# Counting the degrees of a graph: ten matmuls by a column of ones, or a sum on VectorE and two

## The chip, the cores and the metric

The kernel is one launch on one core of a Trainium2 chip. The metric is the device time of that launch in microseconds, as the median of several runs. One further run was taken by the hardware profiler, and the rows below are from it.

## The reference, cut to what matters

A layer of a network on a graph of 1250 nodes (padded to 1280) and 20,000 edges. The input is normalised, and three things are added to it: a graph convolution, a linear attention ("mixing") and, after a second norm, a mixture of eight experts with a shared one. The change touches the graph convolution alone:

```
row, col = edges and one self edge for each node
h    = xn @ W.T + b                                  # 1250 x 1024
deg  = zeros(nodes).at[row].add(1.0)                 # how many edges leave a node
norm = deg ** -0.5 at row  *  deg ** -0.5 at col
out  = segment_sum(norm * h[col], row)
```

The kernel has the edges as a matrix of counts A (1280 x 1280: how often each edge is in the list, with the self edges), so deg is the row sum of A, and out is D A D h with D the diagonal of deg ** -0.5.

## The kernel before

It runs phase by phase: the keys and values of the mixing; the matrix M of the mixing and the counts A; then `features_and_aggregate`, where the change is; then mixing, shared expert and routing; then the experts. Each phase ends with all engines meeting, after which GpSimd clears the phase's semaphores. Products are made of float32 split into a high part (`_hi`, the type float32r that TensorE multiplies) and the rest (`_lo`): `mm3` (L113) is three matmuls, lo by hi, hi by lo and hi by hi (L115, L116, L117).

`features_and_aggregate` works on ten tiles of 128 nodes, in two loops. In the first, TensorE makes for each tile t `features` (48 matmuls of 512 columns: two halves of the output, eight slices of the contraction, three parts each, into `ph`), and then `degree`: ten matmuls by `ones`, a tile of 128x2, one for each block of 128x128 counts in `deg_at`, added into `pdeg`. The block is the stationary operand: its 128 rows (L1032, then L1038 for j = 1 to 9) are summed over the partitions, so the result has one degree for each node of the tile. If `wide` is above 0 (more than 4095 counts in some block of rows) a low part of the counts, `at_lo`, is added too; here it isn't, and that branch is skipped.

VectorE waits for `deg_mm`, copies the degree out of PSUM (L992), ScalarE takes the root (L968), VectorE finishes it (`inverse_root`, L104 to L110) and copies it to `dinv` (L996). Then it adds the bias to both halves of the features (L1001), ScalarE scales them to `hs_hi` (L973), and VectorE makes `hs_lo` (L1006). `hold` (L77) is a wait with a one-element instruction behind it.

SyncE issues the loads in one written order: xT of tile 0, the counts `deg_at` of tile 0, xT of tile 1, the bias, and then for each tile, after waits, the next counts and the next xT. `deg_at` has one buffer, so its next load waits for `deg_mm`. After the loop come the first counts for the aggregation (`at_hi`), x, xT for the next phase and the matrix M.

In the second loop TensorE multiplies, for each tile, the ten blocks of counts by `hs_lo` and `hs_hi` (`aggregate`, L1070 and L1076) into `pagg`, and VectorE adds the result to x1 (L1017). The tenth block of the first of these needs `hs_lo` of the last tile.

Of the kernel before, what the change touches and what calls it, by code (L numbers as in the profile page):

```python
# [6 lines left out]
F32 = mybir.dt.float32  # L7
F32R = mybir.dt.float32r
# [4 lines left out]
ALU = mybir.AluOpType  # L13
ACT = mybir.ActivationFunctionType
AX = mybir.AxisListType.X
# [5 lines left out]
T = 128  # L21
NT = N // T
# [5 lines left out]
class Phase(ExitStack):  # L28
# [5 lines left out]
    def sem(self, name):  # L34
        self.sems.append(self.nc.alloc_semaphore(name))
        return self.sems[-1]
# [21 lines left out]
def hold(carrier, sem, value):  # L58


    carrier.eng.wait_ge(sem, value)
    if not isinstance(value, int):
        return carrier.issue()
# [793 lines left out]
def wide_counts(eng, scr):  # L857

    return eng.value_load(scr["wide"][0:1, 0:1], min_val=0, max_val=1)
# [14 lines left out]
def features_and_aggregate(nc, io, scr):  # L874

    with Phase(nc) as ctx:
        sb = lambda n, s, d: ctx.enter_context(nc.sbuf_tensor(n, s, d))
# [6 lines left out]
        bias, h_b = sb("p4_bias", [T, D], F32), sb("p4_h_b", [T, D], F32)  # L884
        x1 = sb("p4_x1", [T, 2, D], F32)
        ones = sb("p4_ones", [T, 2], F32R)
        small, dinv = sb("p4_small", [T, 8], F32), sb("p4_dinv", [T, NT], F32)
        hs_hi, hs_lo = sb("p4_hs_hi", [T, NT, D], F32R), sb("p4_hs_lo", [T, NT, D], F32R)
        ph = [ps(f"p4_h{b}", [T, HALF]) for b in range(4)]
# [14 lines left out]
        @block.sync  # L904
        def _(sp):
            wide = wide_counts(sp, scr)

            def loads(t, b):
                load_tile(sp, xT_hi[:, b, :].bitcast(F32), scr["xT_hi"], t, x_in[b])
                load_tile(sp, xT_lo[:, b, :].bitcast(F32), scr["xT_lo"], t, x_in[b])  # L910

            def load_degree(t):
                load_tile(sp, deg_at[:, :].bitcast(F32), scr["AT_hi"], t, deg_in)
                with sp.If(wide > 0):
                    load_tile(sp, at_lo[:, :].bitcast(F32), scr["AT_lo"], t, deg_lo_in)

            loads(0, 0)
            load_degree(0)
            loads(1, 1)
            sp.dma_start(bias[:, :], io["gb"].to_broadcast([T, D])).then_inc(bias_in, 16)  # L920
            sp.wait_ge(deg_mm, 1)
            load_degree(1)
            with sp.Fori(1, NT // 2) as i:
                for b in range(2):
                    t = 2 * i + b
                    sp.wait_ge(h_mm, 2 * (t - 1))
                    loads(t, b)
                    sp.wait_ge(deg_mm, t)
                    load_degree(t)

            def load_counts(t):
                load_tile(sp, at_hi[:, t % 2, :].bitcast(F32), scr["AT_hi"], t, at_in[t % 2])

            def load_x(t):
                load_piece(sp, x1[:, t % 2, :], x_dram, t, x1_in[t % 2])

            for t in range(2):
                load_counts(t)
                load_x(t)
            for b in range(2):  # L940
                sp.wait_ge(h_mm, 2 * (NT - 2 + b) + 2)
                load_tile(sp, xT_hi[:, b, :].bitcast(F32), scr["xT_hi"], b, scr["xT_first"][b])
                load_tile(sp, xT_lo[:, b, :].bitcast(F32), scr["xT_lo"], b, scr["xT_first"][b])
            for c in range(C):
                sp.dma_start(w_raw[:, c, :], scr["M"][c, :, :]).then_inc(scr["m_in"][c], 16)
            sp.wait_ge(deg_mm, NT)
            for t in range(NT):
                with sp.If(wide > 0):
                    if t:
                        sp.wait_ge(agg_mm, 2 * t)  # L950
                    load_tile(sp, at_lo[:, :].bitcast(F32), scr["AT_lo"], t, at_lo_in)
                if t + 2 < NT:
                    sp.wait_ge(agg_mm, 2 * t + 2)
                    load_counts(t + 2)
                sp.wait_ge(agg_added, 2 * t + 2)
                sp.dma_start(scr["x1"][t, :, :], x1[:, t % 2, :]).then_inc(x1_out[t], 16)
                if t + 2 < NT:
                    sp.wait_ge(x1_out[t], 16)
                    load_x(t + 2)
        @block.scalar  # L960
        def _(act):
            carrier = Carrier(nc, scr, act, "scalar")
            for c in range(C):
                split(nc, act, None, w_raw[:, c, :], w_hi[:, c, :], None, w_in[c], 16, w_hi_done, None, c)

            def root(t):
                hold(carrier, deg_ready, t + 2)
                nc.scalar.activation(small[:, 1:2], small[:, 0:1], ACT.Sqrt).then_inc(root_ready, 1)  # L968

            def tile(t):  # L970
                for h in range(2):
                    hold(carrier, hb_done, 2 * t + h + 5)
                    nc.scalar.activation(hs_hi[:, bass.ds(t, 1), h * HALF:(h + 1) * HALF].rearrange("p o n -> p (o n)"),  # L973
                                         h_b[:, h * HALF:(h + 1) * HALF], ACT.Copy, scale=dinv[:, bass.ds(t, 1)]).then_inc(hi_done, 1)

            with act.Fori(0, NT) as t:
                root(t)
                tile(t)
            act.wait_ge(h_mm, 2 * NT)
            for c in range(C):  # L980
                split(nc, act, None, w_raw[:, c, :], w_hi[:, c, :], None, scr["m_in"][c], 16, m_hi_done, None, c)

        @block.vector
        def _(dve):
            nc.vector.memset(ones[:, :].bitcast(F32), 1.0).then_inc(ones_ready, 1)
            for c in range(C):
                split(nc, None, dve, w_raw[:, c, :], w_hi[:, c, :], w_lo[:, c, :], None, 0, w_hi_done, w_lo_done, c)
            dve.wait_ge(bias_in, 16)

            def tile(t, b):  # L990
                dve.wait_ge(deg_mm, t + 1)
                nc.vector.tensor_copy(small[:, 0:1], pdeg[:, 0:1]).then_inc(deg_ready, 1)  # L992
                dve.wait_ge(root_ready, t + 1)
                inverse_root(nc, dve, small, step, 4 * t)
                dve.wait_ge(step, 4 * t + 4)
                nc.vector.tensor_copy(dinv[:, bass.ds(t, 1)], small[:, 6:7]).then_inc(dinv_ready, 1)  # L996
                dve.wait_ge(dinv_ready, t + 1)
                for h in range(2):
                    at = slice(h * HALF, (h + 1) * HALF)
                    dve.wait_ge(h_mm, 2 * t + h + 1)  # L1000
                    nc.vector.tensor_tensor(h_b[:, at], ph[2 * b + h][:, :], bias[:, at], ALU.add).then_inc(hb_done, 1)  # L1001
                for h in range(2):
                    at = slice(h * HALF, (h + 1) * HALF)
                    dve.wait_ge(hi_done, 2 * t + h + 1)
                    flat = lambda x: x[:, bass.ds(t, 1), at].rearrange("p o n -> p (o n)")
                    nc.vector.scalar_tensor_tensor(flat(hs_lo), h_b[:, at], dinv[:, bass.ds(t, 1)], flat(hs_hi).bitcast(F32), ALU.mult, ALU.subtract).then_inc(lo_done, 1)  # L1006

            with dve.Fori(0, NT // 2) as i:
                for b in range(2):
                    tile(2 * i + b, b)  # L1010

            for t in range(NT):
                dve.wait_ge(x1_in[t % 2], 16 * (t // 2) + 16)
                for h in range(2):
                    at = slice(h * HALF, (h + 1) * HALF)
                    dve.wait_ge(agg_mm, 2 * t + h + 1)
                    nc.vector.scalar_tensor_tensor(x1[:, t % 2, at], pagg[h][:, :], dinv[:, t:t + 1], x1[:, t % 2, at], ALU.mult, ALU.add).then_inc(agg_added, 1)  # L1017
                if t < C:
                    split(nc, None, dve, w_raw[:, t, :], w_hi[:, t, :], w_lo[:, t, :], None, 0, m_hi_done, m_lo_done, t)

        @block.tensor
        def _(pe):
# [5 lines left out]

            def degree(t):
                pe.wait_ge(deg_ready, t + 1)  # L1030
                pe.wait_ge(deg_in, 16 * t + 16)
                pe.matmul(pdeg[:, :], deg_at[:, 0:T], ones[:, :], start=True, stop=False)  # L1032
                with pe.If(wide > 0):
                    pe.wait_ge(deg_lo_in, 16 * t + 16)
                    for j in range(NT):
                        pe.matmul(pdeg[:, :], at_lo[:, j * T:(j + 1) * T], ones[:, :], start=False, stop=False)
                for j in range(1, NT):
                    m = pe.matmul(pdeg[:, :], deg_at[:, j * T:(j + 1) * T], ones[:, :], start=False, stop=j == NT - 1)  # L1038
                m.then_inc(deg_mm, 1)

            def features(t, b, first=False):
                pe.wait_ge(x_in[b], 16 * (t - b) + 32)
# [1021 lines left out]
```

## Time and profile before

| | |
|---|---|
| median of 3 runs | 1767.65 us (1766.55 to 1767.98) |
| the profiled execution, its own time | 1765.35 us |
| its span, from first to last instruction | 1763.6 us |
| TensorE busy | 1644.2 us, 93% |
| VectorE busy | 728.5 us, 41% |
| ScalarE busy | 453.8 us, 26% |
| GpSimd busy | 250.2 us, 14% |
| mean granted clock of TensorE | 0.972 of full speed |
| the features loop | from 484.28 to 609.4 us of the span |
| the ten degree blocks in it | 100 matmuls |

The profiled execution took 1.75 us more than its span and 2.3 us less than the median of the runs. TensorE is called PE in the rows (its weight loads PEld), VectorE DVE, ScalarE ACT, GpSimd POOL and SyncE SP. Matmuls are pipelined, so that the durations of neighbours overlap: what one costs is read from the distance between starts.

### The profile page before, as it was taken

How to read it: one execution, taken by the hardware profiler on the slowest of the kernel's cores; microseconds unless marked ns; L12 is line 12 of the kernel's file. 1: busy time of each engine (PE TensorE's matmuls, PEld its weight loads, DVE VectorE, ACT ScalarE, POOL GpSimd, SP SyncE). 2: the span in 40 equal slices, each digit the busy share in tenths (PEclk: the TensorE clock that was granted, in tenths of full speed). 3: DMA queues.
4: the chain of work that ended last, by engine and by line, in shares of the span. 5: the costliest groups of instructions: out<-in, count | busy, mean ns of one | idle time of the engine just before them, and what ended most of it. 6: DMA issues, size and time to landing. Idle time of an engine off the chain costs nothing. (4 is left out here: it accounts for less than half of the span.)

```text
span 1763.6 us, 24113 instructions
## 1 busy us (share of the span) xinstructions
PE 1644.2 (93%) x7847; PEld 1319.0 (75%) x7848; DVE 728.5 (41%) x1498; ACT 453.8 (26%) x872; POOL 250.2 (14%) x447
## 2 busy tenths in 40 slices
PE   6999868999599999899997899999999999999996
PEld 5878745666288788787776688888888888888885
DVE  8431287665432322455555414242332424142421
ACT  3231141111211110133333413232332323141411
POOL 3211121110000000000000112222222222222221
PEclk9999979999899999899999899999999999999998
DMA  7401032221543665622324435344352626253222
GB/s 295 158 31 41 24 123 63 78 77 54 177 143 127 229 215 167 216 96 105 112 72 191 179 59 156 96 151 110 69 184 63 198 60 195 54 163 84 60 52 59
DMA packets 77896, 210.96 MB, mean 120 GB/s; under 512 B 7033, under 2 KB 30329, under 8 KB 77841
## 3 DMA queue, kind: packets, MB, share of 16 engines
q1 hardware_dynamic: 63696, 160.88, 25.5%
q0 software_dynamic: 14144, 49.36, 12.6%
q8 instruction: 34, 0.56, 0.1%
q14 instruction: 22, 0.17, 0.0%
HBM read 152.76 MB, written 59.51 MB: 120 GB/s over the span
## 5 line engine op out<-in xcount | busy, mean ns | idle before, releaser
L1883 DVE TENSOR_TENSOR p_a<-p_sg,p_u 128x512 f32<-128x512 f32 x43 | 29.6, 689 | 342.4 <-PE p_u L117 342.4
L115 PE MATMUL p_y<-p_d_hi,p_aT_lo 128*128 128x512 f32 x364 | 147.3, 405 | 1.9 <-DVE p_aT_lo L1893 1.4
L115 PE MATMUL p_g<-p_gu_hi,p_xT_lo 128*128 128x512 f32 x344 | 140.4, 408 | 5.4 <-DVE p_gu_lo L1867 3.5
L117 PE MATMUL p_y<-p_d_hi,p_aT_hi 128*128 128x512 f32 x364 | 142.5, 391 | 0.0
L116 PE MATMUL p_y<-p_d_lo,p_aT_hi 128*128 128x512 f32 x364 | 142.3, 391 | 0.0
L117 PE MATMUL p_g<-p_gu_hi,p_xT_hi 128*128 128x512 f32 x344 | 135.2, 393 | 0.0
L116 PE MATMUL p_g<-p_gu_lo,p_xT_hi 128*128 128x512 f32 x344 | 134.8, 392 | 0.0
L117 PE MATMUL p_u<-p_gu_hi,p_xT_hi 128*128 128x512 f32 x344 | 134.0, 389 | 0.0
L115 PE MATMUL p_u<-p_gu_hi,p_xT_lo 128*128 128x512 f32 x344 | 133.9, 389 | 0.0
L116 PE MATMUL p_u<-p_gu_lo,p_xT_hi 128*128 128x512 f32 x344 | 133.8, 389 | 0.0
L77 ACT COPY spare<-spare 1x1 f32<-1x1 f32 x120 | 22.7, 189 | 374.6 <-PE p_g L117 163.9
L79 POOL TENSOR_TENSOR spare<-spare 1x1 f32<-1x1 f32 x213 | 39.0, 183 | 560.8 <-DMA out_x<-p_y,p_to 217.4
L1820 ACT CAST p_xT_hi<-p_xT 128x512 fp32r<-128x512 f32 x88 | 47.4, 589 | 238.1 <-PE p_xT L1925 238.1
L838 PE MATMUL p_acc<-p_row,p_col 128*128 x528 | 104.4, 351 | 4.5 <-issue 3.5
L785 DVE TENSOR_SCALAR p_row<-p_nodes,p_src 128x1280 f16 x176 | 95.9, 545 | 0.0
L1889 DVE TENSOR_SCALAR p_y<-p_y,row_weights 128x512 f32<-128x512 f32 x43 | 32.2, 749 | 153.5 <-PE p_y L117 146.7
L838 PEld LDWEIGHTS p_acc<-p_row,p_col 128*128 x528 | 52.2, 99 | 56.0 <-issue 19.7
L115 PEld LDWEIGHTS p_g<-p_gu_hi,p_xT_lo 128*128 128x128 f32 x344 | 65.0, 189 | 23.1 <-DVE p_gu_lo L1867 6.1
L117 PEld LDWEIGHTS p_y<-p_d_hi,p_aT_hi 128*128 128x128 f32 x364 | 68.6, 188 | 15.2
L115 PEld LDWEIGHTS p_y<-p_d_hi,p_aT_lo 128*128 128x128 f32 x364 | 68.7, 189 | 14.8 <-DVE p_aT_lo L1893 1.6
L115 PE MATMUL p_h<-matrix_hi,xT_lo_ring 128*128 128x512 f32 x160 | 65.1, 407 | 14.8 <-DMA xT_lo_ring<-xT_lo 14.8
L1790 POOL DMA_INDIRECT out_x<-p_y,p_to x43 | 75.1, 1748 | 25.8 <-issue 25.8
(336 smaller groups left out, 3506.8 us busy)
## 6 DMA issues: line engine op xcount, KB each, us to landing
gu_raw<-in_gate_up SPq DMA_DIRECT2D x64, 512.0 KB, 6.1
d_raw<-in_down SPq DMA_DIRECT2D x32, 512.0 KB, 7.0
p_x<-in_x SPq DMA_DIRECT2D x20, 512.0 KB, 4.8
xT_hi_ring<-xT_hi SPq DMA_DIRECT2D x20, 512.0 KB, 4.3
xT_lo_ring<-xT_lo SPq DMA_DIRECT2D x20, 512.0 KB, 5.6
AT_hi<-p_hi SPq DMA_DIRECT2D x10, 640.0 KB, 3.7
p_deg_at<-AT_hi SPq DMA_DIRECT2D x10, 640.0 KB, 3.9
p_at_hi<-AT_hi SPq DMA_DIRECT2D x10, 640.0 KB, 4.7
```

Of the source, the lines that this page charges most:

```text
L77: return self.nc.scalar.copy(at, zero)
L79: return self.nc.gpsimd.tensor_tensor(at, zero, zero, ALU.add)
L115: pe.matmul(out, lhs_lo, rhs_hi, start=start, stop=False)
L116: pe.matmul(out, lhs_hi, rhs_lo, start=False, stop=False)
L117: return pe.matmul(out, lhs_hi, rhs_hi, start=False, stop=stop)
L785: i = nc.vector.tensor_scalar(one(row, at, j), nodes[:, :], src2[:, bass.ds(p, 1), j], None, ALU.is_equal)
L838: m = pe.matmul(acc[b][k][0:T, 0:z - a], one(col, at, j), one(row, at, j)[:, a:z], start=False, stop=False)
L1790: pool.indirect_dma_start(out=out, out_offset=bass.IndirectOffsetOnAxis(ap=to_cell[:, 0:1].bitcast(U32), axis=0), in_=y[:, :], in_offset=N ...
L1820: nc.scalar.copy(xT_hi[:, h * HALF:(h + 1) * HALF], pxT[h][:, :]).then_inc(xT_hi_done, 1)
L1883: nc.vector.tensor_tensor(a[:, :], sg[:, :], pu[:, :], ALU.mult).then_inc(a_done, 1)
L1889: nc.vector.tensor_scalar(y[:, HALF:D], py[1][:, :], scr["row_weights"][:, bass.ds(slot, 1)], None, ALU.mult).then_inc(y_dve, 1)
```

## The change

The ten blocks of a tile's counts are added on VectorE, elementwise, to one block of 128x128 (`deg_part`, a reduction over j of `deg_at` read as 128 groups of ten elements that lie 512 bytes apart; in the wide case also `deg_low`). The sum, `deg_sum`, is split: ScalarE copies its high part (`sum_hi`), VectorE subtracts (`sum_lo`), and TensorE multiplies these two by `ones`, instead of ten blocks. VectorE does its part for tile t in front of its wait for `deg_mm` of tile t, so behind its work for tile t - 1. SyncE's waits for `deg_mm` become waits for `sum_done`, which comes when `deg_at` has been read. TensorE no longer waits for `deg_in` but for `sum_lo_done`. Five tiles of 128x128 and five semaphores are new, and VectorE reads `wide` into a register once.

```
--- before.py
+++ after.py
@@ -884,6 +884,10 @@
         bias, h_b = sb("p4_bias", [T, D], F32), sb("p4_h_b", [T, D], F32)
         x1 = sb("p4_x1", [T, 2, D], F32)
         ones = sb("p4_ones", [T, 2], F32R)
+        deg_part, deg_low, deg_sum = (sb(f"p4_deg_{n}", [T, T], F32) for n in ("part", "low", "sum"))
+        sum_hi, sum_lo = sb("p4_sum_hi", [T, T], F32R), sb("p4_sum_lo", [T, T], F32R)
+        part_done, low_zero = sem("p4_part"), sem("p4_low_zero")
+        sum_done, sum_hi_done, sum_lo_done = sem("p4_sum"), sem("p4_sum_hi"), sem("p4_sum_lo")
         small, dinv = sb("p4_small", [T, 8], F32), sb("p4_dinv", [T, NT], F32)
         hs_hi, hs_lo = sb("p4_hs_hi", [T, NT, D], F32R), sb("p4_hs_lo", [T, NT, D], F32R)
         ph = [ps(f"p4_h{b}", [T, HALF]) for b in range(4)]
@@ -918,14 +922,14 @@
             load_degree(0)
             loads(1, 1)
             sp.dma_start(bias[:, :], io["gb"].to_broadcast([T, D])).then_inc(bias_in, 16)
-            sp.wait_ge(deg_mm, 1)
+            sp.wait_ge(sum_done, 1)
             load_degree(1)
             with sp.Fori(1, NT // 2) as i:
                 for b in range(2):
                     t = 2 * i + b
                     sp.wait_ge(h_mm, 2 * (t - 1))
                     loads(t, b)
-                    sp.wait_ge(deg_mm, t)
+                    sp.wait_ge(sum_done, t)
                     load_degree(t)
 
             def load_counts(t):
@@ -943,7 +947,7 @@
                 load_tile(sp, xT_lo[:, b, :].bitcast(F32), scr["xT_lo"], b, scr["xT_first"][b])
             for c in range(C):
                 sp.dma_start(w_raw[:, c, :], scr["M"][c, :, :]).then_inc(scr["m_in"][c], 16)
-            sp.wait_ge(deg_mm, NT)
+            sp.wait_ge(sum_done, NT)
             for t in range(NT):
                 with sp.If(wide > 0):
                     if t:
@@ -963,6 +967,10 @@
             for c in range(C):
                 split(nc, act, None, w_raw[:, c, :], w_hi[:, c, :], None, w_in[c], 16, w_hi_done, None, c)
 
+            def degree_high(t):
+                hold(carrier, sum_done, t + 1)
+                nc.scalar.copy(sum_hi[:, :], deg_sum[:, :]).then_inc(sum_hi_done, 1)
+
             def root(t):
                 hold(carrier, deg_ready, t + 2)
                 nc.scalar.activation(small[:, 1:2], small[:, 0:1], ACT.Sqrt).then_inc(root_ready, 1)
@@ -974,6 +982,7 @@
                                          h_b[:, h * HALF:(h + 1) * HALF], ACT.Copy, scale=dinv[:, bass.ds(t, 1)]).then_inc(hi_done, 1)
 
             with act.Fori(0, NT) as t:
+                degree_high(t)
                 root(t)
                 tile(t)
             act.wait_ge(h_mm, 2 * NT)
@@ -987,7 +996,22 @@
                 split(nc, None, dve, w_raw[:, c, :], w_hi[:, c, :], w_lo[:, c, :], None, 0, w_hi_done, w_lo_done, c)
             dve.wait_ge(bias_in, 16)
 
+            nc.vector.memset(deg_low[:, :], 0.0).then_inc(low_zero, 1)
+            dve.wait_ge(low_zero, 1)
+            wide = wide_counts(dve, scr)
+            by_node = lambda x: x[:, :].bitcast(F32).rearrange("p (j i) -> p i j", i=T)
+
             def tile(t, b):
+                dve.wait_ge(deg_in, 16 * t + 16)
+                nc.vector.tensor_reduce(deg_part[:, :], by_node(deg_at), AX, ALU.add)
+                with dve.If(wide > 0):
+                    dve.wait_ge(deg_lo_in, 16 * t + 16)
+                    nc.vector.tensor_reduce(deg_low[:, :], by_node(at_lo), AX, ALU.add)
+                nc.vector.memset(small[0:1, 7:8], 0.0).then_inc(part_done, 1)
+                dve.wait_ge(part_done, t + 1)
+                nc.vector.tensor_tensor(deg_sum[:, :], deg_part[:, :], deg_low[:, :], ALU.add).then_inc(sum_done, 1)
+                dve.wait_ge(sum_hi_done, t + 1)
+                nc.vector.tensor_tensor(sum_lo[:, :], deg_sum[:, :], sum_hi[:, :].bitcast(F32), ALU.subtract).then_inc(sum_lo_done, 1)
                 dve.wait_ge(deg_mm, t + 1)
                 nc.vector.tensor_copy(small[:, 0:1], pdeg[:, 0:1]).then_inc(deg_ready, 1)
                 dve.wait_ge(root_ready, t + 1)
@@ -1028,15 +1052,9 @@
 
             def degree(t):
                 pe.wait_ge(deg_ready, t + 1)
-                pe.wait_ge(deg_in, 16 * t + 16)
-                pe.matmul(pdeg[:, :], deg_at[:, 0:T], ones[:, :], start=True, stop=False)
-                with pe.If(wide > 0):
-                    pe.wait_ge(deg_lo_in, 16 * t + 16)
-                    for j in range(NT):
-                        pe.matmul(pdeg[:, :], at_lo[:, j * T:(j + 1) * T], ones[:, :], start=False, stop=False)
-                for j in range(1, NT):
-                    m = pe.matmul(pdeg[:, :], deg_at[:, j * T:(j + 1) * T], ones[:, :], start=False, stop=j == NT - 1)
-                m.then_inc(deg_mm, 1)
+                pe.wait_ge(sum_lo_done, t + 1)
+                pe.matmul(pdeg[:, :], sum_lo[:, :], ones[:, :], start=True, stop=False)
+                pe.matmul(pdeg[:, :], sum_hi[:, :], ones[:, :], start=False, stop=True).then_inc(deg_mm, 1)
 
             def features(t, b, first=False):
                 pe.wait_ge(x_in[b], 16 * (t - b) + 32)
```

## Rows read from the trace of the kernel before

**Rows 1.** The page: its first lines and the chain that ended last, by engine.
```profile
span 1763.6 us, 24113 instructions
PE 1644.2 (93%) x7847; PEld 1319.0 (75%) x7848; DVE 728.5 (41%) x1498; ACT 453.8 (26%) x872; POOL 250.2 (14%) x447
...
PE 38%; ACT 2%; DVE 2%; issue 1%; POOL 0%; DVEq 0%; ACTq 0%; POOLq 0%
```

**Rows 2.** Windows: stretch, length, each engine's busy time (instructions), granted clock, DMA, GB/s.
```profile
484.00:610.00 126.00, 125.72 (x582) 103.37 (x583) 38.94 (x96) 19.32 (x59) 0.00 (x0) 0.98 0.44 158
...
614.00:620.00 6.00, 5.40 (x16) 4.31 (x17) 1.30 (x2) 3.25 (x4) 0.00 (x0) 0.72 1.02 411
620.00:630.00 10.00, 10.00 (x44) 8.11 (x43) 2.64 (x3) 5.14 (x5) 0.00 (x0) 1.00 0.76 266
```

**Rows 3.** Waits of TensorE from 484 to 725 us: total, times, longest.
```profile
PE p_h L115 <- DMA xT_lo_ring<-xT_lo: 14.8, 1, 14.8
PE p_mix L115 <- PEq L49: 3.5, 1, 3.5
PE p_agg L1070 <- DVE p_hs_lo L1006: 2.8, 1, 2.8
```

**Rows 4.** Timeline around the degree block of tile 1: start, duration, instruction.
```profile
499.12 0.39 PE L117 MATMUL p_h<-matrix_hi,xT_hi_ring 128*128 128x512 f32 x1
...
509.62 0.39 PE L117 MATMUL p_h<-matrix_hi,xT_hi_ring 128*128 128x512 f32 x1
...
509.85 0.17 PE L1032 MATMUL p_deg<-p_ones,p_deg_at 128*128 128x2 f32 x1
...
510.88 0.48 PE L115 MATMUL p_h<-matrix_hi,xT_lo_ring 128*128 128x512 f32 x1
...
511.20 0.40 PE L116 MATMUL p_h<-matrix_lo,xT_hi_ring 128*128 128x512 f32 x1
```

**Rows 5.** The tile p_deg: duration least/median/most, first and last start.
```profile
L1032 PE MATMUL p_deg<-p_ones,p_deg_at x10: 166/166/166, 497.5 to 608.4; 128*128 128x2 f32 x10
```

**Rows 6.** Timeline of VectorE, tile 0, in brackets the idle time before.
```profile
498.74 0.16 DVE L992 COPY p_small<-p_deg 128x1 f32<-128x1 f32 x1 [9.74 <-PE p_deg L1038]
...
499.46 0.22 DVE L106 SCALAR_TENSOR_TENSOR p_small<-p_small 128x1 f32<-128x1 f32 x1
499.71 0.15 DVE L108 TENSOR_SCALAR p_small<-p_small 128x1 f32<-128x1 f32 x1
...
502.24 1.46 DVE L1006 SCALAR_TENSOR_TENSOR p_hs_lo<-p_h_b,p_dinv,p_hs_hi 128x512 f32 x2 [0.48 <-ACT p_hs_hi L973]
```

**Rows 7.** Groups of VectorE and ScalarE: count | busy, mean ns of one | idle before.
```profile
L1485 DVE TENSOR_REDUCE r_at_slot<-r_starts 1x64 f32<-1x448 f32 x1 | 0.9, 928 | 0.0
...
L1410 DVE TENSOR_REDUCE r_rank<-r_gt 128x16 f32<-128x128 f32 x5 | 1.4, 287 | 0.2
...
L1396 DVE TENSOR_REDUCE r_sum<-r_exp 128x2 f32<-128x16 f32 x5 | 0.9, 170 | 1.4 <-ACT r_exp L1259 1.4
...
L1409 DVE TENSOR_TENSOR r_gt<-r_gt,r_eq 128x128 f32<-128x128 f32 x5 | 1.5, 293 | 0.2
...
L777 DVE TENSOR_SCALAR p_self_row<-p_nodes,p_own 128x1280 bf16<-128x1280 f16 x10 | 5.5, 552 | 13.7 <-issue 13.7
...
L241 ACT CAST p_g_hi<-p_b 128x128 fp32r<-128x128 f32 x2 | 0.5, 272 | 0.0
```

**Rows 8.** Timeline of SyncE's issues, before tile 0 and after tile 8.
```profile
480.20 0.43 SPq L866 DMA_DIRECT2D p_deg_at<-AT_hi  x1
480.86 0.33 SPq L866 DMA_DIRECT2D xT_hi_ring<-xT_hi  x1
...
482.16 0.46 SPq L920 DMA_DIRECT2D p_bias<-in_gb  x1
...
597.42 0.33 SPq L866 DMA_DIRECT2D p_deg_at<-AT_hi  x1
598.16 0.34 SPq L866 DMA_DIRECT2D p_at_hi<-AT_hi  x1
```

**Rows 9.** DMA issues from 474 to 620 us: KB each, median us to landing.
```profile
p_deg_at<-AT_hi SPq DMA_DIRECT2D x10, 640.0 KB, 3.9
...
p_bias<-in_gb SPq DMA_DIRECT2D x1, 512.0 KB, 7.6
```

**Rows 10.** Timeline of VectorE before tile 0: ones, and the split of W.
```profile
478.81 0.06 DVE L985 MEMSET p_ones<- 128x2 f32 x1 [18.82 <-PEq L49]
479.83 9.17 DVE L132 TENSOR_TENSOR matrix_lo<-matrix_raw,matrix_hi 128x1024 fp32r<-128x1024 f32 x8 [0.96 <-ACT matrix_hi L129]
```

**Rows 11.** Timeline of TensorE after the last degree block.
```profile
614.60 0.57 PE L1070 MATMUL p_agg<-p_hs_lo,p_at_hi 128*128 128x512 f32 x1 [2.81 <-DVE p_hs_lo L1006]
614.97 4.05 PE L1076 MATMUL p_agg<-p_hs_hi,p_at_hi 128*128 128x512 f32 x10
```

More of the change, by code:

```diff
@@ L886, in features_and_aggregate @@
         ones = sb("p4_ones", [T, 2], F32R)
+        deg_part, deg_low, deg_sum = (sb(f"p4_deg_{n}", [T, T], F32) for n in ("part", "low", "sum"))
+        sum_hi, sum_lo = sb("p4_sum_hi", [T, T], F32R), sb("p4_sum_lo", [T, T], F32R)
+        part_done, low_zero = sem("p4_part"), sem("p4_low_zero")
+        sum_done, sum_hi_done, sum_lo_done = sem("p4_sum"), sem("p4_sum_hi"), sem("p4_sum_lo")
         small, dinv = sb("p4_small", [T, 8], F32), sb("p4_dinv", [T, NT], F32)
@@ L920, in _ @@
             sp.dma_start(bias[:, :], io["gb"].to_broadcast([T, D])).then_inc(bias_in, 16)
-            sp.wait_ge(deg_mm, 1)
+            sp.wait_ge(sum_done, 1)
             load_degree(1)
@@ L927, in _ @@
                     loads(t, b)
-                    sp.wait_ge(deg_mm, t)
+                    sp.wait_ge(sum_done, t)
                     load_degree(t)
@@ L964, in _, with degree_high @@
                 split(nc, act, None, w_raw[:, c, :], w_hi[:, c, :], None, w_in[c], 16, w_hi_done, None, c)
+            def degree_high(t):
+                hold(carrier, sum_done, t + 1)
+                nc.scalar.copy(sum_hi[:, :], deg_sum[:, :]).then_inc(sum_hi_done, 1)
             def root(t):
@@ L976, in _ @@
             with act.Fori(0, NT) as t:
+                degree_high(t)
                 root(t)
@@ L988, in _ @@
             dve.wait_ge(bias_in, 16)
+            nc.vector.memset(deg_low[:, :], 0.0).then_inc(low_zero, 1)
+            dve.wait_ge(low_zero, 1)
+            wide = wide_counts(dve, scr)
+            by_node = lambda x: x[:, :].bitcast(F32).rearrange("p (j i) -> p i j", i=T)
             def tile(t, b):
+                dve.wait_ge(deg_in, 16 * t + 16)
+                nc.vector.tensor_reduce(deg_part[:, :], by_node(deg_at), AX, ALU.add)
+                with dve.If(wide > 0):
+                    dve.wait_ge(deg_lo_in, 16 * t + 16)
+                    nc.vector.tensor_reduce(deg_low[:, :], by_node(at_lo), AX, ALU.add)
+                nc.vector.memset(small[0:1, 7:8], 0.0).then_inc(part_done, 1)
+                dve.wait_ge(part_done, t + 1)
+                nc.vector.tensor_tensor(deg_sum[:, :], deg_part[:, :], deg_low[:, :], ALU.add).then_inc(sum_done, 1)
+                dve.wait_ge(sum_hi_done, t + 1)
+                nc.vector.tensor_tensor(sum_lo[:, :], deg_sum[:, :], sum_hi[:, :].bitcast(F32), ALU.subtract).then_inc(sum_lo_done, 1)
                 dve.wait_ge(deg_mm, t + 1)
@@ L1030, in degree @@
                 pe.wait_ge(deg_ready, t + 1)
[L1031 to L1039, printed above, removed]
+                pe.wait_ge(sum_lo_done, t + 1)
+                pe.matmul(pdeg[:, :], sum_lo[:, :], ones[:, :], start=True, stop=False)
+                pe.matmul(pdeg[:, :], sum_hi[:, :], ones[:, :], start=False, stop=True).then_inc(deg_mm, 1)
             def features(t, b, first=False):
```

2 lines of the change are left out of this document (1 added, 1 removed).

## The prediction

> **What bounds the kernel now.** First the page: its first lines show TensorE busy for 93% of the span and the others far below, and the chain that ended last has TensorE as the only engine with a large share [rows 1]. That is a mean over the whole kernel, so the stretch of the change is read by itself. The window from 484 to 610 us has TensorE busy for 125.72 of 126 us, VectorE for 38.94 and ScalarE for 19.32, at a granted clock of 0.98 [rows 2]. Then TensorE's waits: in the features loop there is none behind the first load (14.8 us, before 484 us), and the next is 2.8 us at the end, for `hs_lo` of the last tile [rows 3]. So TensorE's queue sets the pace of the ten tiles, and whatever leaves that queue shortens the stretch, as long as nothing that takes its place is late.
>
> How much of it is the degree block? Features alone go in steps of 0.233 us: from L117 at 499.12 to L117 at 509.62 are 45 matmuls, so 10.50 / 45 = 0.2333 [rows 4]. Tile follows tile at (608.4 - 497.5) / 9 = 12.32 us [rows 5]. The 48 matmuls of features take 48 x 0.2333 = 11.20, so the degree block costs 1.12 us of each tile. The timeline agrees: from L117 (509.62) to the second features matmul behind the block (511.20) are 1.58 us, where two steps of features would be 0.47: 1.11 more [rows 4]. Within it, the ten small matmuls take 510.88 - 509.85 = 1.03, so 0.103 each, and 0.09 is lost on the step behind them (0.32 instead of 0.233).
>
> **The change part by part.**
>
> *TensorE: ten matmuls become two.* They are of the same kind and shape (a weight load of 128x128, 2 columns), so two take 2 x 0.103 = 0.21, and the 0.09 behind them I keep: 0.30. If the 0.09 and the start of the first are part of the ten's cost and scale too, it is 2 x 0.112 = 0.22. I take 0.26, so 1.12 - 0.26 = 0.86 saved for each tile, 8.6 us for ten. Bounds: a pair cannot be dearer than two features matmuls with the step behind, 2 x 0.233 + 0.09 = 0.56 (5.6 us saved in all); and if the pair hid wholly beside the features' last stream, the whole 1.12 would go (11.2 us).
>
> *VectorE: what is added, and is it in time?* For each tile: a reduction of 128x1280 to 128x128, a skipped branch, a memset, an addition and a subtraction of 128x128; on ScalarE an L77 and a copy of 128x128. The addition and subtraction are like L1409, 0.29 each; the copy like L241, 0.27 (that one reads PSUM) [rows 7]; the memset like L985, 0.06 [rows 10]; the step through `hold` is some 0.1 from start to start, and a hand-over on VectorE with a semaphore is 499.71 - 499.46 - 0.22 = 0.03, four of them 0.12 [rows 6]. Together 1.13. The skipped branch: SyncE has the same one behind each load of `deg_at`, and the next issue starts 480.86 - 480.20 - 0.43 = 0.23 us after it in one place, and 598.16 - 597.42 - 0.33 = 0.41 in the other [rows 8]. I take 0.4: 1.5 us without the reduction.
>
> The reduction is not in this trace at this size. Dense float32 groups: from 16 to 128 elements costs 287 - 170 = 117 ns, 1.04 ns an element, so 1280 would take 0.17 + 1264 x 0.00104 = 1.5 us; that is the low bound. The one reduction that steps through memory is L1485, 64 groups of seven elements that lie 256 bytes apart: 928 ns for 448 elements, (928 - 150) / 448 = 1.74 ns an element with a fixed 150 ns that I estimate from the small ones, so 0.15 + 1280 x 0.00174 = 2.4 us for this one [rows 7]. The new reduction steps through memory as well, so I take 2.4. The high bound is L1485 scaled with its fixed part, 928 x 1280 / 448 = 2.65 us; its groups lie 512 bytes apart, not 256, which no row prices. The page "SBUF — State Buffer" of the Trainium skill says, in "Door 1: The DMA port swizzle", that each access that leaves a 16-byte line pays a penalty, without its size; L1485 against L1410 agrees in direction, by a factor of 1.7. The page "VectorE: DVE Perf Modes" ("Rules for kernel authors") calls this reduction the slowest operation on VectorE and advises against it on a hot path, which would speak against the change. By its float32 table (2293 ns for 2048 elements at the same 1x mode) it would take an estimated 1.43 us dense.
>
> So VectorE and ScalarE take 2.4 + 1.5 = 3.9 us from the start of the reduction to `sum_lo_done`. The time that they have: VectorE ends tile 0 at 502.24 + 1.46 = 503.70 [rows 6], and TensorE comes to the degree block of tile 1 at 509.85 [rows 4]. That is 6.15 us, so 2.2 us are to spare in each tile, and the new work costs nothing on the path: the features matmuls of the next tile cover it. Were the cover gone, all 3.9 us would stand on it. Behind the waiting instructions on VectorE stands only the same tile's L992, which cannot run before the degree anyway; on ScalarE, the root of the same tile. VectorE's tail (L992 to L1006, 4.96 us from 498.74 to 503.70) is as long as before.
>
> *Tile 0.* VectorE's split of W ends at 479.83 + 9.17 = 489.00 [rows 10], and the bias, issued at 482.16, lands some 7.6 later, at 489.8 [rows 8, 9]. The register read comes there too; SyncE does the same in front of its first issue. 489.8 + 3.9 = 493.7, and TensorE asks at 497.5 [rows 5]. In time.
>
> *The load of `deg_at`.* It now waits for `sum_done`, not `deg_mm`. VectorE reaches `sum_done` of tile t some 5.0 + 3.2 = 8.2 us after the degree of tile t - 1, that is 3 us before the degree of tile t. The load takes 3.9 us [rows 9], and VectorE wants it 5.0 us after that degree, so it lands 4 us early. On SyncE's queue it stands behind the next xT loads, which wait for `h_mm` of a tile that is already done. After tile 8 the loads of `at_hi`, x and more come some 5 us earlier, beside features that do not wait for loads. Nothing gained, nothing lost: TensorE has no wait for a load there now [rows 3].
>
> *The end of the loop.* Before, nine matmuls of the aggregation run and TensorE then waits for `hs_lo` until 614.60 [rows 11]. The distance from `deg_mm` of the last tile to that `hs_lo` is VectorE's tail, unchanged, and `deg_mm` comes earlier by the same 0.86 as the queue. So the last tile's saving counts too, and the wait stays at 2.8.
>
> *The end of the phase.* GpSimd clears five semaphores more. TensorE waits 3.5 us there for all of it with 26 of them [rows 3]; even if that were all clearing, five would be 3.5 / 26 x 5 = 0.7, at least 0. I take 0.3.
>
> Sum: 10 x 0.86 - 0.3 = 8.3 us saved, 1763.6 to 1755.3 in the span of the profiled execution. The runs' median stands 4.05 above that span, so 1767.65 - 8.3 = 1759.3 us, 0.5% less. All later phases are set going by semaphores and move forward with it.
>
> **The rivals.**
>
> *A. The reduction is late (slower).* Every tile then waits on TensorE's side of the degree block for VectorE. It begins when the reduction takes more than 2.4 + 2.2 = 4.6 us (3.6 ns an element), and from 4.6 + 0.86 = 5.5 us on the kernel is no longer faster. At 7 us (5.5 ns an element) it would be (7 - 4.6) x 10 - 8.3 = 15.7 us slower, 1783. For it: the stride of 512 bytes on all partitions has no row. Against it: it needs more than twice the price of the only strided row. 7%. A wait of that kind could also let the granted clock fall, as it did behind the wait of 2.8 us (0.72 in the window from 614 to 620) [rows 2, 11].
>
> *B. The skipped branch on VectorE stalls.* VectorE's L777, behind a loop's start and two register reads, has 13.7 us of issue in front of ten, 1.37 each [rows 7]. At that price the branch takes 1.0 us more than I took, of the 2.2 to spare: still hidden. The page "Runtime: NRT & Kernel Launch" of the Trainium skill ("Instruction fetch mechanics") says that a taken branch to a page of code that is not near waits for a fetch; no run here shows that on VectorE. A stall is exposed from 0.4 + 2.2 = 2.6 us on, and at 2.6 + 0.86 = 3.5 us it takes back the saving of a tile: 1759.3 + 9 x 0.86 = 1767, no change. At 3.1 us it would be 1763.8. At the time of a load of `deg_at`, 3.9 us [rows 9], it would be 1759.3 + 9 x 1.3 = 1771. I give 10% to what lies between my case and no change, this cause or others.
>
> *C. The pair costs more than its share.* At the bound of 0.56 for a pair the kernel takes 1767.65 - 5.6 + 0.3 = 1762.4. I count it within my forecast's own range.
>
> *D. The clock.* The aggregation's first eleven matmuls behind the wait take 619.0 - 614.6 = 4.4 us, where at steps of 0.233 they would take 2.6: the fall of the clock costs 1.8 us [rows 2, 11]. With less of the small matmuls in front the clock may not fall, and the kernel would take 1757.5. The stop of 2.8 us stays, so I think it falls as before. 10%.
>
> **How the numbers follow.** My case 73% (1757.5 to 1762.5 by itself, its bounds being the pair's 0.22 to 0.56, the clearing and a microsecond for the medians), D 10%, B and what is like it 10%, A 7%. A change of 0.2% is 3.5 us, about what measurement of this kernel can tell from none. Faster by more than that: my case, D and a third of B, 0.85; I take 0.83. Within it: 0.09. Slower: 0.08. The range takes in D and the nearer part of B: 1756.0 to 1764.0.
>
> **What would show it.** In the profile after: 20 matmuls into `pdeg`; tile after tile at 11.46 us instead of 12.32; no wait of TensorE on `sum_lo`; the reduction at 2.4 us, starting right behind L1006; loads of `deg_at` issued before `deg_mm`; the wait of 2.8 us at the end unchanged. It would be wrong if the reduction takes over 4.6 us, or if a wait on VectorE stands in front of the pair.

## The result, and the profile after

| | before | after |
|---|---|---|
| median | 1767.65 us | 1755.79 us (1754.76 to 1760.05, 5 runs) |
| the profiled execution, its own time | 1765.35 us | 1755.79 us |
| its span | 1763.6 us | 1754.0 us |

The ratio is 0.9938, with a 95% interval of 0.9924 to 0.9953: 8.3 to 13.4 us less; 11.9 by the medians, 11.0 by the ratio. The forecast was 8.3 us less, 1759.3. Faster, as forecast, and by more: the median lies 0.2 us under the lower end of the stated range, 1756.0 (the mean of the five runs, 1756.5, lies inside it).

The page of the profile after: TensorE has lost 80 matmuls, VectorE gained 41 instructions and 29.7 us.

```profile
span 1754.0 us, 24042 instructions
PE 1632.2 (93%) x7767; PEld 1308.2 (75%) x7768; DVE 758.2 (43%) x1539; ACT 457.8 (26%) x892; POOL 250.6 (14%) x447
```

The timeline of TensorE at the pair of tile 1, which answers to [rows 4], and the two of the tile `p_deg` that answer to [rows 5]:

```profile
509.23 0.39 PE L117 MATMUL p_h<-matrix_hi,xT_hi_ring 128*128 128x512 f32 x1
509.46 0.17 PE L1056 MATMUL p_deg<-p_ones,p_sum_lo 128*128 128x2 f32 x1
509.48 0.25 PE L1057 MATMUL p_deg<-p_ones,p_sum_hi 128*128 128x2 f32 x1
509.60 0.48 PE L115 MATMUL p_h<-matrix_hi,xT_lo_ring 128*128 128x512 f32 x1
509.91 0.40 PE L116 MATMUL p_h<-matrix_lo,xT_hi_ring 128*128 128x512 f32 x1
```

```profile
L1056 PE MATMUL p_deg<-p_ones,p_sum_lo x10: 166/166/166, 498.0 to 600.8; 128*128 128x2 f32 x10
...
L1016 DVE COPY p_small<-p_deg x10: 157/158/159, 498.4 to 601.1; 128x1 f32<-128x1 f32 x10
```

From L117 to the second features matmul behind the pair are 509.91 - 509.23 = 0.68 us, 0.21 more than two steps of features, where it was 1.11 more. Tiles follow one another at (600.8 - 498.0) / 9 = 11.42 us instead of 12.32.

The timeline of VectorE before the pair of tile 9. The reduction starts as L1030 ends, and `sum_lo` is there at 597.83 + 0.29 = 598.12, while TensorE comes to the pair at 600.82: 2.7 us to spare.

```profile
593.19 1.46 DVE L1030 SCALAR_TENSOR_TENSOR p_hs_lo<-p_h_b,p_dinv,p_hs_hi 128x512 f32 x2 [0.45 <-ACT p_hs_hi L981]
594.56 2.48 DVE L1006 TENSOR_REDUCE p_deg_part<-p_deg_at 128x128 f32<-128x1280 f32 x1
596.98 0.06 DVE L1010 MEMSET p_small<- 1x1 f32 x1
597.08 0.29 DVE L1012 TENSOR_TENSOR p_deg_sum<-p_deg_part,p_deg_low 128x128 f32<-128x128 f32 x1
597.83 0.29 DVE L1014 TENSOR_TENSOR p_sum_lo<-p_deg_sum,p_sum_hi 128x128 fp32r<-128x128 f32 x1 [0.46 <-ACT p_sum_hi L972]
```

The waits of TensorE from 476 to 720 us are the three of [rows 3], with none on `sum_lo`:

```profile
PE p_h L115 <- DMA xT_lo_ring<-xT_lo: 14.8, 1, 14.8
PE p_mix L115 <- PEq L49: 3.8, 1, 3.8
PE p_agg L1088 <- DVE p_hs_lo L1030: 2.8, 1, 2.8
```

And the timeline of TensorE behind the last pair, against [rows 11]:

```profile
600.96 2.34 PE L1088 MATMUL p_agg<-p_hs_lo,p_at_hi 128*128 128x512 f32 x9
606.11 0.50 PE L1088 MATMUL p_agg<-p_hs_lo,p_at_hi 128*128 128x512 f32 x1 [2.81 <-DVE p_hs_lo L1030]
606.45 2.52 PE L1094 MATMUL p_agg<-p_hs_hi,p_at_hi 128*128 128x512 f32 x10
```

The wait is the same 2.8 us, but the ten matmuls behind it take 2.52 us instead of 4.05: they run at the higher of TensorE's two clocks (2.4 GHz, steps of 0.233 us), and before the change they began at the lower (1.2 GHz). The window from 606 to 612 us has a granted clock of 1.00 (the third figure from the end of the line), where [rows 2] has 0.72 for 614 to 620:

```profile
606.00:612.00 6.00, 5.89 (x25) 4.80 (x26) 0.80 (x2) 4.00 (x4) 0.00 (x0) 1.00 1.03 415
```

The whole difference of the two spans, cut at points that both timelines have (us from the span's start; the last column is how much longer or shorter the stretch that ends there became):

| the stretch ends at | before | after | change of its length |
|---|---|---|---|
| first features matmul | 484.28 | 484.96 | +0.68 (all that is in front of the loop) |
| first matmul of the aggregation | 609.44 | 600.96 | -9.16 |
| its tenth, behind the wait | 614.60 | 606.11 | -0.01 |
| its last ten | 704.84 | 694.79 | -1.56 |
| first matmul of the mixing | 710.83 | 701.08 | +0.30 |
| end of the span | 1763.6 | 1754.0 | +0.15 |

The sum is -9.6. The degree blocks gave 9.0 of the 9.2 (the stretch from the first block to the aggregation is 102.92 us instead of 111.91), tile 0's features the other 0.2, the clock behind the wait 1.6, and the stretch with the semaphores' clearing took 0.3 back. Another 0.8 was lost in stretches whose code the change leaves alone. The larger part of it is the later start of the features. Over all traces they start at 484.28 to 484.63 us in three with the old loop and at 484.47 to 487.28 in ten with the new one, so the change may have a part in it; nothing here shows one. The medians differ by 2.3 us more than the spans, and that much comes from which execution was profiled: the one before was itself 2.3 us under its median, the one after just on it.

### The profile page after: what moved, and what is told of

It is laid out like the page before. It is cut to its first block and busy times, and to the rows that moved or that the text cites. A ratio compares the mean times of both kernels' runs of the same rounds, so it can differ in the third digit from the quotient of the medians.

```text
span 1754.0 us, 24042 instructions
## 1 busy us (share of the span) xinstructions
PE 1632.2 (93%) x7767; PEld 1308.2 (75%) x7768; DVE 758.2 (43%) x1539; ACT 457.8 (26%) x892; POOL 250.6 (14%) x447
## 5 line engine op out<-in xcount | busy, mean ns | idle before, releaser
L117 PE MATMUL p_y<-p_d_hi,p_aT_hi 128*128 128x512 f32 x364 | 142.5, 392 | 0.0
L117 PE MATMUL p_g<-p_gu_hi,p_xT_hi 128*128 128x512 f32 x344 | 135.2, 393 | 0.0
L117 PE MATMUL p_u<-p_gu_hi,p_xT_hi 128*128 128x512 f32 x344 | 134.0, 390 | 0.0
L117 PEld LDWEIGHTS p_y<-p_d_hi,p_aT_hi 128*128 128x128 f32 x364 | 68.6, 189 | 15.2
L115 PEld LDWEIGHTS p_y<-p_d_hi,p_aT_lo 128*128 128x128 f32 x364 | 68.7, 189 | 14.8 <-DVE p_aT_lo L1911 1.6
L115 PE MATMUL p_h<-matrix_hi,xT_lo_ring 128*128 128x512 f32 x160 | 64.9, 406 | 14.8 <-DMA xT_lo_ring<-xT_lo 14.8
```

The lines of the kernel that those rows point to most:

```text
L115: pe.matmul(out, lhs_lo, rhs_hi, start=start, stop=False)
L117: return pe.matmul(out, lhs_hi, rhs_hi, start=False, stop=stop)
```

## The experiments

They ran in three batches, each on another chip, with the kernel before beside them each time; its medians there were 1767.35, 1767.65 and 1767.07 us, and each ratio is to the runs of its own batch. The first run is of the changed kernel itself, as the measure.

> The changed kernel unaltered, as the measure of the others. Its median stood 11.9 us below the one before, while its profiled span was only 9.6 us shorter. Theory (the small matmuls' time and one fall of the clock less): the difference of spans over many runs is 9.3 us where the clock falls behind the wait for hs_lo in both, some 10.9 where it falls only in the kernel before; so a ratio of 0.9938 to 0.9947. Rival (something else moves with the change): the ratio lies clearly under 0.993 again, and the traces show time that neither the loop nor the aggregation's start accounts for.

Measured: 1758.46 us (1755.55 to 1759.64), ratio 0.9947, interval 0.9933 to 0.9962. The loop and the wait are as after (first and last pair at 498.0 and 600.8 us), and the clock fell this time behind the wait:

```profile
606.10 0.79 PE L1088 MATMUL p_agg<-p_hs_lo,p_at_hi 128*128 128x512 f32 x1 [2.81 <-DVE p_hs_lo L1030]
606.70 3.53 PE L1094 MATMUL p_agg<-p_hs_hi,p_at_hi 128*128 128x512 f32 x10
```

So the same program has the fall in one execution and not in another. The gain is 8.9 us here, where the first measurement had 11.9. That is within what the theory expected (a ratio of 0.9938 to 0.9947), and nothing speaks for the rival.

**The eight matmuls put back.** Into `degree`, between its two matmuls (`blank` is a tile of zeros):

```
+                for _ in range(8):
+                    pe.matmul(pdeg[:, :], blank[:, :], ones[:, :], start=False, stop=False)
```

> The changed kernel with eight further matmuls of 128x2 by a block of zeros between the two of each tile, so ten as before, and everything else as changed. Theory (the gain is the time of eight small matmuls in TensorE's queue): tiles follow one another at 12.3 us again, 0.9 more than in the changed kernel, and the kernel is as slow as before the change within 2 us. Rival (the gain comes from earlier loads and from the branch that left TensorE's program): tiles stay near 11.4 to 11.6 us and most of the gain stays. For the clock: if the small matmuls in front of the aggregation make it fall behind the wait of 2.8 us, the first ten matmuls by hs_hi take 4.0 us here; if it falls or not as it happens, either of 2.5 and 4.0.

Measured: 1767.65 us, ratio 1.0002 (0.9993 to 1.0011). The whole gain is gone, within 1.6 us. All of VectorE's new work, the earlier loads and the missing branch are still there, so they neither give nor cost more than that; the eight small matmuls are worth the gain. The pace is (608.8 - 498.0) / 9 = 12.31 us:

```profile
L1058 PE MATMUL p_deg<-p_ones,p_sum_lo x10: 166/166/166, 498.0 to 608.8; 128*128 128x2 f32 x10
```

**A second reduction, dense.** It reads the same `deg_at` as 128 groups of ten neighbours:

```
+                nc.vector.tensor_reduce(deg_more[0][:, :], deg_at[:, :].bitcast(F32).rearrange("p (i j) -> p i j", j=NT), AX, ALU.add)
```

> The changed kernel with a second reduction of deg_at for each tile, over ten neighbouring elements, into a tile that nobody reads. Theory: VectorE had 2.7 us to spare in each tile; the dense reduction takes 1.5 us (1.04 ns an element), so it stays covered, and the time is that of the changed kernel within 0.2%. Rival (VectorE's work is near the path, and its load beside TensorE costs something already): 10 x 1.5 = 15 us or a good part of it is added. If the stride doesn't matter the dense one takes 2.47 us too, which would still be just covered.

Measured: 1755.99 us, ratio 0.9940 (0.9926 to 0.9953), the time of the changed kernel. Both reductions, of the same 1280 elements to 128:

```profile
L1007 DVE TENSOR_REDUCE p_deg_part<-p_deg_at x10: 2460/2472/2478, 492.8 to 594.7; 128x128 f32<-128x1280 f32 x10
L1008 DVE TENSOR_REDUCE p_deg_more<-p_deg_at x10: 1469/1477/1486, 495.2 to 597.1; 128x128 f32<-128x1280 f32 x10
```

The stride of 512 bytes costs 2.47 against 1.48 us, a factor of 1.67, and 1.48 us more on VectorE in each tile are covered: 1.3 us are still to spare before the last pair.

**The strided reduction three times.**

```
+                for n in range(2):
+                    nc.vector.tensor_reduce(deg_more[n][:, :], by_node(deg_at), AX, ALU.add)
```

> The changed kernel with the strided reduction of deg_at made three times for each tile (two go into tiles that nobody reads). Theory: two more at 2.47 us are 4.9 us against 2.7 to spare, so TensorE waits 2.2 us in front of the degree matmuls of nine or ten tiles, 20 to 22 us in all, more if the clock falls behind those waits. Rival (the time to spare was misread, for instance as the tail shifts with it): a cost far from 20 us, either near 0 or near 49.

Measured: 1781.93 us (4 runs), ratio 1.0085 (1.0069 to 1.0102); 23.5 us over `again`. The cost is the one that the theory expected. First a wait of TensorE in its waits from 476 to 740 us, then the pairs: (625.0 - 501.8) / 9 = 13.69 us a tile, 2.27 more than after, where 2 x 2.47 - 2.7 = 2.24 was expected. Nine times 2.27 are 20.4, and tile 0 adds 2.7: its pair starts 16.3 us after the first features matmul, in `again` 13.6.

```profile
PE p_deg L1059 <- DVE p_sum_lo L1017: 14.6, 10, 3.5
```

```profile
L1059 PE MATMUL p_deg<-p_ones,p_sum_lo x10: 242/242/341, 501.8 to 625.0; 128*128 128x2 f32 x10
```

The profile writes only 14.6 us down as waiting, in very unequal parts, though the ten pairs follow one another evenly, 13.6 to 13.8 us apart. The reason is TensorE's clock. Behind the waits of 3.5, 1.8 and three times 2.0 us it fell, the first features matmuls of those tiles ran slower, and the next wait was as much shorter; behind five waits of 0.3 to 1.6 us it stayed up. One tile of each kind, first the pair, then the window behind it with its granted clock (1.00 and 0.74):

```profile
515.54 0.24 PE L1059 MATMUL p_deg<-p_ones,p_sum_lo 128*128 128x2 f32 x1 [0.49 <-DVE p_sum_lo L1017]
597.55 0.24 PE L1059 MATMUL p_deg<-p_ones,p_sum_lo 128*128 128x2 f32 x1 [2.01 <-DVE p_sum_lo L1017]
```

```profile
515.50:522.00 6.50, 6.46 (x28) 5.27 (x29) 4.91 (x11) 1.85 (x6) 0.00 (x0) 1.00 0.76 265
597.50:604.00 6.50, 6.29 (x21) 5.09 (x22) 4.81 (x11) 1.85 (x6) 0.00 (x0) 0.74 0.77 256
```

So the pace is now set by VectorE's chain (its tail, three reductions, the sum), and the fallen clock costs nothing on top of it that shows. Rival A is a real mechanism, and the change lies 2.7 us on the near side of it. In terms of the reduction it would begin at 2.47 + 2.7 = 5.2 us, not at the forecast's 4.6.

**The loads as late as before.** SyncE's three waits for `sum_done` are waits for `deg_mm` again.

```
-            sp.wait_ge(sum_done, 1)
+            sp.wait_ge(deg_mm, 1)
```

> The changed kernel with SyncE's waits put back to deg_mm, so that the loads of the counts leave as late as before the change. Theory (no load is waited for on TensorE): the time is that of the changed kernel, ratio 0.9935 to 0.995. The load of deg_at then lands some 4 us after the degree of the tile before, when VectorE asks for it after 5.0 us; so it is just in time. Rival (the earlier loads carry part of the gain, the part of it that the forecast missed): 1 to 3 us slower than the changed kernel.

Measured: 1759.1 us, ratio 0.9951 (0.9937 to 0.9965), within the noise of `again`. The load of tile 1's counts leaves at 500.23 instead of 494.85. With the median of 3.9 us from issue to landing it is there at some 504.1, and VectorE reduces it at 505.10 without a wait: 1.0 us to spare. The pairs go from 499.9 to 602.7, at 11.42 us as in `again`. The earlier loads carry no part of the gain that shows.

**The wait at the end filled.** The aggregation's first tile, reordered: for both halves the nine finished blocks first.

```
+                for h in range(2):
+                    for j in range(NT - 1):
+                        if h == 0:
+                            pe.wait_ge(lo_done, 2 * j + 2)
+                        pe.matmul(pagg[h][:, :], counts(j), hs_lo[:, j, col(h)], start=j == 0, stop=False)
+                        pe.matmul(pagg[h][:, :], counts(j), hs_hi[:, j, col(h)], start=False, stop=False)
+                pe.wait_ge(lo_done, 2 * NT)
...
```

> The changed kernel with the first tile of the aggregation in another order: for both halves first the matmuls of the nine finished blocks (by hs_lo and hs_hi), then those of the tenth, which needs the last tile's hs_lo. Theory: 27 more matmuls stand in front of the wait of 2.8 us, 6.3 us of work, so the wait goes and no fall of the clock can follow it: 2.8 us less than the changed kernel, 4.3 where the clock had fallen. Rival (the wait moves elsewhere, for instance to pagg or to the counts of the next tile): less than 1 us gained, with a new wait of TensorE in the first 20 us of the aggregation.

Measured: 1753.35 us (1752.29 to 1754.83), ratio 0.9921 (0.9908 to 0.9935), the fastest version. The wait of 2.8 us is gone, and 0.6 is left in another place (where the rival expected a wait, but a smaller one), since both halves of the first tile now end together and the next tile waits for `pagg` to be read:

```profile
PE p_agg L1088 <- DVE p_x L1041: 0.6, 1, 0.6
```

From the first aggregation matmul (601.58) to the mixing (699.39) are 97.8 us, where the changed kernel had 100.1 and, with the fall, 101.4 (`again`, 600.95 to 702.34). So the new order takes 2.3 us from that stretch, and 3.6 against the trace with the fall, where 2.8 and 4.3 were expected; the difference is the 0.6 that is left.

**One matmul instead of two.** VectorE writes the sum straight into `sum_hi`, and ScalarE's copy and VectorE's subtraction go; exact only where no low part of the counts is loaded, as here.

```
-                pe.matmul(pdeg[:, :], sum_lo[:, :], ones[:, :], start=True, stop=False)
-                pe.matmul(pdeg[:, :], sum_hi[:, :], ones[:, :], start=False, stop=True).then_inc(deg_mm, 1)
+                pe.matmul(pdeg[:, :], sum_hi[:, :], ones[:, :], start=True, stop=True).then_inc(deg_mm, 1)
```

> The changed kernel with the sum written straight into the type that TensorE takes, and one matmul instead of two; the high and low split of the sum is left out, which is exact only in the case of these inputs, where no low part of the counts is loaded. Theory: one small matmul less in each tile, 0.11 us, so tiles at 11.31 us and 1.1 us in all; ScalarE's and VectorE's part of the split were covered and give nothing. Rival (the fixed cost behind a degree block, and not the number of matmuls, is what is left): tiles stay at 11.42.

Measured: 1757.26 us, ratio 0.9946 (0.9932 to 0.9959): by time it can't be told from `again`. By the trace tiles follow at (599.5 - 497.8) / 9 = 11.30 us, 0.12 less, as the theory has it:

```profile
L1053 PE MATMUL p_deg<-p_ones,p_sum_hi x10: 166/166/166, 497.8 to 599.5; 128*128 128x2 f32 x10
```

**Twenty semaphores more.** The edit is one line, `idle = [sem(f"p4_idle{n}") for n in range(20)]`.

> The changed kernel with twenty more semaphores that nobody uses, which GpSimd clears at the end of the phase. The stretch from the start of the last ten matmuls of the aggregation to the first matmul of the mixing was 5.99 us before and 6.29 after. Theory (each semaphore cleared costs some 0.06 us on the path): 7.5 us here. Rival (the 0.30 is chance): 6.0 to 6.4 us here.

Measured: 1760.11 us (3 runs), ratio 0.9958 (0.9943 to 0.9972), 1.7 us over `again`. The timeline of TensorE at the end of the phase:

```profile
696.57 2.49 PE L1095 MATMUL p_agg<-p_hs_hi,p_at_hi 128*128 128x512 f32 x10
704.16 0.76 PE L115 MATMUL p_mix<-matrix_hi,xT_lo_ring 128*128 128x512 f32 x1 [5.10 <-PEq L49]
```

704.16 - 696.57 = 7.59 us, where it was 6.29 with 31 semaphores and 5.99 with 26. So 1.30 / 20 = 0.065 and 0.30 / 5 = 0.06 us for each semaphore more, as the theory has it.

**The filled wait on the kernel before, both edits on the kernel after, and the kernel before once more.**

> The kernel before the change, with the aggregation's first tile in the order of fill_wait, so that no wait for hs_lo and no fall of the clock behind it can be. With fill_wait it shows the change by itself, free of that fall. Theory (the change is worth 9 us of small matmuls less 0.3 for the semaphores): this kernel is 8.7 us slower than fill_wait, so about 1762.0, and 3 to 5.5 us faster than the kernel before. Rival (a part of the gain has another place than the ten degree blocks): the distance to fill_wait is over 10.5 us.

> The changed kernel with the new order of fill_wait and the one matmul of one_matmul together (exact only where no low part of the counts is loaded). Theory: the two gains add, 1.1 us under fill_wait, so about 1752.2. Rival: no faster than fill_wait.

> The kernel before the change, unaltered, for a second trace of it. Theory (whether the clock falls behind the wait for hs_lo is chance, in this kernel as in the changed one): the ten matmuls by hs_hi behind the wait take anything from 2.5 to 4.1 us here; the ratio is 1.000 within its interval. Rival (the fall belongs to the ten small matmuls in front): again 3.8 to 4.1 us, which one more trace makes likelier but can't show.

Measured: `before_fill` 1763.64 us, ratio 0.9982 (0.9974 to 0.9991), 10.3 us over `fill_wait`, between what theory and rival had put, so the times don't decide (and the two ran on different chips). The traces do, for the theory. From the first pair or block to the first matmul of the aggregation are 609.66 - 497.81 = 111.85 us here and 601.58 - 498.67 = 102.91 in `fill_wait`, 8.9 less. From the first features matmul on it is 125.03 and 116.57, only 8.5 less, because tile 0 happened to take 0.5 longer in `fill_wait`. That is the clock again. Behind the wait of 14.8 us for the first load TensorE starts the features at its lower clock, and the clock comes up sooner in one execution than in another: from the first features matmul to the pair of tile 0 are 12.7 us in `dense_too` and 14.1 in `loads_as_before`, and all others but `three_sums`, where VectorE is late, lie between. The window from 488 to 492 us of these two, with granted clocks of 0.93 and 0.50:

```profile
488.00:492.00 4.00, 4.00 (x18) 3.21 (x17) 2.41 (x3) 0.00 (x0) 0.00 (x0) 0.93 0.56 226
488.00:492.00 4.00, 4.00 (x11) 3.03 (x11) 2.65 (x4) 0.00 (x0) 0.00 (x0) 0.50 0.64 257
```

`both` 1753.97 us, ratio 0.9922 (0.9910 to 0.9935): by time the same as `fill_wait`, a miss of the expected 1.1 us. Its trace has the gain: tiles at 11.30 us, and from the pair of tile 0 to the mixing 199.63 us against 200.72, 1.1 less. Its features start at 487.3 us, 2 us later than most, in front of all that was edited, and its tile 0 takes 14.0 us. Why the median of five runs shows nothing is open. `before_again` 1768.27 us, ratio 1.0004 (0.9995 to 1.0013); one of its 12 runs took 2094.71 us at a mean granted clock of 0.747, where the others had 0.970 to 0.973; what lowered it nothing here shows. In the kernel's trace the clock fell behind the wait as in the first:

```profile
614.80 0.50 PE L1070 MATMUL p_agg<-p_hs_lo,p_at_hi 128*128 128x512 f32 x1 [2.83 <-DVE p_hs_lo L1006]
615.14 4.08 PE L1076 MATMUL p_agg<-p_hs_hi,p_at_hi 128*128 128x512 f32 x10
```

The ten matmuls by `hs_hi` behind the wait, over the traces with the old order:

| small matmuls in front | kernels | us |
|---|---|---|
| ten | before, before_again, ten_matmuls | 4.05, 4.08, 3.85 |
| one or two | after, dense_too | 2.52, 2.50 |
| one or two | again, loads_as_before, twenty_sems, one_matmul | 3.53, 3.83, 3.58, 3.82 |

`three_sums` is left out of this table, since its wait there is only 1.4 us; its ten matmuls took 2.52.

## Why the prediction was right, and by how much it was short

The mechanism was right in each step; the size was short by 3.5 us. In the span of the profiled executions it was short by 1.3 us (1755.3 forecast, 1754.0 measured): 0.39 by the pair, 1.57 by the clock behind the wait and 0.17 by tile 0, less the 0.83 lost elsewhere. The other 2.3 us are the distance from span to median, which the forecast carried over from the profiled execution before. Point by point:

- **What bounds the stretch: right.** TensorE's queue. `ten_matmuls` gives back the whole gain with nothing but eight small matmuls.
- **The size of the pair: 0.22, not 0.26 us.** The step "I take 0.26" lay between two ways of reading the block of ten; the lower was right. The pair takes 12.32 - 11.42 = 0.90 off its old 1.12, and the fixed 0.09 behind the block was not on top of its share: a small matmul costs 0.11 (0.12 for the one that `one_matmul` took away). That is 0.4 us more in ten tiles than forecast.
- **VectorE in time: right, by 2.7 us where 2.2 was forecast.** The reduction was forecast at 2.4 and took 2.47 us; the whole chain to `sum_lo_done` 3.56 instead of 3.9, because the skipped branch took nothing of the 0.4 that SyncE's row had suggested (the memset behind it begins at 596.98, as the reduction ends). The forecast of the strided price from L1485 held at twice its stride. The page "SBUF — State Buffer" of the Trainium skill ("Door 1: The DMA port swizzle") names a penalty for leaving a 16-byte line. This case agrees in direction, with 1.48 us dense and 2.47 strided; that the penalty makes the whole difference no run shows.
- **Tile 0 and the loads: right.** Its first reduction started at 492.01, 2.2 us later than forecast, of which 1.26 are "issue" in the profile, where the register read stands. Its sum was still 2.5 us early (495.56 against 498.04).
- **The end of the loop: right** in that the wait stays at 2.8 us and the last tile counts.
- **The semaphores: right,** 0.3 us, now by a slope of 0.065 for each. The forecast's 0.3 was a choice within 0 to 0.7, so that it was met so well is luck.
- **Rival A: didn't happen,** and is real: `three_sums` pays for all that goes beyond 2.7 us of cover. Its threshold was 0.6 us too low in the forecast (4.6 for the reduction, 5.2 by the traces), and its fall of the clock came true behind five of the ten waits, without a cost on the path.
- **Rival B: didn't happen.** The memset behind the skipped branch has 0.0 us of idle time in front of it in the ten tiles. The page "Runtime: NRT & Kernel Launch" of the Trainium skill ("Instruction fetch mechanics") warns of taken branches whose target lies outside the part of the program that was fetched. This branch skips one wait and one reduction, so no run here tests that. Nor does one show what it would cost behind an instruction shorter than the 2.47 us of the reduction.

```profile
L1010 DVE MEMSET p_small<- 1x1 f32 x10 | 0.6, 59 | 0.0
```

- **Rival D: it happened in the profiled execution,** with 1.6 us, and I had given it 10%. Its price of 1.8 was read too high: 4.4 us counts the last matmul's tail beside the next one, and by starts it is 618.86 - 614.60 = 4.26, a fall of 1.7. The reason given for it doesn't hold as a rule: with one or two small matmuls in front the clock still fell in four traces of six, and in `three_sums` behind five of the ten waits. Whether ten of them make a fall likelier or longer is open. With ten it fell in three traces of three, and the ten matmuls by `hs_hi` took 3.85 to 4.08 us against 3.53 to 3.83. That fits both chance and a weak effect; nine traces don't decide it. What is shown is that one program does both, so the fall should have been a term with a spread, not a case. Tile 0's start at the lower clock is another such term, 1.4 us wide, and the prediction doesn't have it.
- **The distance to the median.** Forecast 8.3, measured 11.9 and, in `again`, 8.9. The traces account for 9.0 of ten tiles less 0.3, and 0 to 1.6 by the clock behind the wait: 8.7 to 10.3. The rest of the first measurement is not found in the kernel. The two medians of the changed kernel lie 2.7 us apart, those of the kernel before up to 1.2.
- **The chances:** those for a gain over 3.5 us add up to 0.86, not 0.85. It changes nothing.

## What to carry to other kernels

When one engine's queue sets the pace, the price of an operation is the distance between starts with it and without it, and small operations count by number: 80 matmuls of two columns were 9 us. The other engine's side is a question of time to spare from tile to tile, read as the gap between the end of its last work and the moment when its result is wanted. Work added there was free up to that gap (1.48 us of 2.7) and cost in full from there on (4.9), so the gap (2.7 us here) belongs beside the forecast. After such a change, look at the one wait that is left in the stretch: doing 27 more matmuls in front of it gave 2.3 to 3.6 us more by the traces. And a clock that falls and rises differently from one execution to the next belongs in a forecast as a spread: 1.3 to 1.6 us behind one wait here, 1.4 behind another.

## What the runs showed of the hardware that was not expected

- The clock behind a wait of 2.8 us falls in some executions and not in others of the same program (2.52 and 3.53 us for the same ten matmuls, `after` and `again`). Behind shorter waits it does so within one execution: in `three_sums` after 1.8 and 2.0 us, not after 1.6, 1.4 and less.
- The clock comes back at different times behind the same wait of 14.8 us: the first 48 features matmuls took 12.7 us in `dense_too` and 14.1 in `loads_as_before`.
- A reduction that reads float32 at a stride of 512 bytes takes 1.93 ns an element, a dense one 1.15 (2.47 and 1.48 us for 1280, `dense_too`; the fixed part is in it).
- A skipped branch on VectorE behind a reduction of 2.47 us took no time that the timeline shows (0.0 us in ten tiles of `after`).
- A semaphore more, cleared at the phase's end, costs 0.065 us on TensorE's path (20 more, 1.30 us, `twenty_sems`).
